# Another third member for the merge chain of a head's last block, and none in the very last unit

### Which function is being tuned?

```
xn = layernorm(x)                                   # x: 2048 tokens x 512
q, k, v = xn @ Wq, xn @ Wk, xn @ Wv                 # 16 query heads, 4 key/value heads, 32 wide
w = softmax(causal(q @ k.T / sqrt(32)))
s = (w @ v) @ Wo
f = xn @ W.T + b + (top-2 gated sum over 8 experts of a rank-16 update)
out = x + s * silu(f)
```

### What does the change do?

In block 3 the third member to be merged is step 7 instead of step 8, so VectorE adds step 8 in place of step 7. In the last unit of the kernel (u = 15) the chain has no third member to be merged: step 4 and step 13 go into step 0, and VectorE adds both 7 and 8.

```diff
-        SUMS = {0: "DDPD", 1: "CDDDDCDD", 2: "CDDDCDDDDCDD", 3: "CDDDCDDDCDDDDCDD"}
+        SUMS = {0: "DDPD", 1: "CDDDDCDD", 2: "CDDDCDDDDCDD", 3: "CDDDCDDCDDDDDCDD"}
+        LAST_SUMS = "CDDDCDDDDDDDDCDD"
+
+        def sums_of(u):
+            return SUMS[u % NB] if u < KV * NB - 1 else LAST_SUMS
+
...
         def steps_with(u, letter):
-            return [k for k in range(NS) if unit(k) == u and SUMS[u % NB][steps[k][2]] == letter]
+            return [k for k in range(NS) if unit(k) == u and sums_of(u)[steps[k][2]] == letter]
```

### Where does the old version spend its time?

One profiled execution on the slowest core, in us unless ns is written; L12 is line 12 of the kernel. 1 busy time (PEld: TensorE's weight loads), 2 busy tenths in 40 slices (PEclk: granted clock), 3 DMA queues, 4 the chain that ended last, 5 costly groups with the idle time before them and its releaser, 6 DMA issues.

```text
span 520.7 us, 11046 instructions
## 1 busy us (share of the span) xinstructions
PE 500.7 (96%) x4462; PEld 282.9 (54%) x4462; DVE 349.5 (67%) x456; ACT 341.7 (66%) x582; POOL 128.2 (25%) x129
## 2 busy tenths in 40 slices
PE   7998999999999999999999998999999999979996
PEld 6787888888885433333433433433333333326885
DVE  6566475284244469698669796768796877976454
ACT  3533252342415789898989896988997898983320
POOL 1570000000202230313332203232214223046440
PEclk9899999999998899999999999999999999988999
DMA  7890230320594178369576468675576343773542
GB/s 236 297 349 9 88 115 1 132 70 1 179 217 136 25 160 143 84 120 205 107 150 134 72 133 189 110 134 122 97 148 149 62 72 72 132 175 122 181 163 101
DMA packets 32035, 67.60 MB, mean 130 GB/s; under 512 B 3824, under 2 KB 10992, under 8 KB 30448
## 3 DMA queue, kind: packets, MB, share of 16 engines
q1 hardware_dynamic: 23920, 44.87, 28.8%
q0 software_dynamic: 8064, 22.02, 24.5%
HBM read 29.92 MB, written 14.94 MB: 86 GB/s over the span
## 4 chain that ended last, share of the span: by engine, by line
PE 68%; DVE 14%; ACT 8%; DMA 6%; issue 2%; SPq 0%; DVEq 0%
PE banks L798 16%; PE banks L875 14%; DVE acc L1162 11%; PE banks L730 11%; PE banks L747 10%; PE banks L927 9%; ACT prob L660 7%; DMA prob<-prob 5%; PE banks L895 3%; PE banks L700 2%; DMA g_all<-in_wq 1%; PE banks L890 1%; PE banks L716 1%; DVE meanvar L977 1%; DVE stats L970 0%
## 5 line engine op out<-in xcount | busy, mean ns | idle before, releaser
L660 ACT ACTIVATE prob<-banks 128x512 f32<-128x512 f32 (+3 forms) x432 | 263.2, 797 | 35.2 <-PE banks L798 35.2
L1162 DVE TENSOR_TENSOR acc<-acc,prob 128x2048 f32<-128x2048 f32 (+2 forms) x88 | 164.0, 1864 | 11.4 <-POOL prob L565 1.2
L875 PE MATMUL banks<-prob,v_all 128*32 128x512 f32 (+3 forms) x1280 | 147.6, 544 | 0.0
L798 PEld LDWEIGHTS banks<-q_stack,k_stack 32*128 32x128 f32 x1920 | 81.5, 184 | 113.9 <-ACT prob L660 94.0
L798 PE MATMUL banks<-q_stack,k_stack 32*128 32x512 f32 (+3 forms) x1920 | 142.8, 394 | 0.5 <-ACT prob L660 0.4
L565 POOL TENSOR_SCALAR_AFFINE_SELECT prob<-prob 128x512 f32<-128x512 f32 x64 | 56.7, 904 | 151.0 <-ACT prob L660 151.0
L875 PEld LDWEIGHTS banks<-prob,v_all 128*32 128x32 f32 x1280 | 27.2, 108 | 50.6 <-ACT prob L660 35.9
L1162 DVE TENSOR_TENSOR acc<-prob 128x2048 f32<-128x2048 f32 (+1 forms) x16 | 34.5, 2158 | 29.6 <-ACT prob L660 29.6
L556 POOL DMA_DIRECT2D prob<-prob x24 | 25.9, 1078 | 83.0 <-ACT prob L660 68.2
L1169 DVE STREAM_TRANSPOSE sumT<-banks 128x512 f32<-128x512 f32 x16 | 11.5, 717 | 28.1 <-PE banks L895 28.1
L747 PE MATMUL banks<-wT_h,xT_h 128*128 128x512 f32 x64 | 25.9, 404 | 0.0
(11 more groups left out here) (145 smaller groups left out, 610.2 us busy)
## 6 DMA issues: line engine op xcount, KB each, us to landing
prob<-prob POOLq DMA_DIRECT2D x12, 1024.0 KB, 8.0
prob<-prob POOLq DMA_DIRECT2D x12, 768.0 KB, 7.2
k_stack<-k_scr SPq DMA_DIRECT2D x64, 128.0 KB, 5.4
q_stack<-q_scr SPq DMA_DIRECT2D x32, 256.0 KB, 5.6
x_re<-in_x SPq DMA_DIRECT2D x4, 1024.0 KB, 5.9
out<-o_st SPq DMA_DIRECT2D x16, 256.0 KB, 2.0
x_all<-in_x SPq DMA_DIRECT2D x3, 1024.0 KB, 13.9
x_all<-in_x SPq DMA_DIRECT2D x4, 256.0 KB, 3.7
```

The lines of the kernel that those rows point to most:

```text
L660: a(prob[slot_of[m]][:, g0:g1, c:TB], banks[:, b:b + g1 - g0, c:TB], ACT.Exp, scale=SCALE).then_inc(S["exp_done"], 1)
L798: return mm_(to, k_stack[rows, k_slot, s, col:col + P], q_stack[rows, q_slot, m, q0:TB], start=start, stop=stop, skip_group_check=True)
L875: last = mm_(y_bank[g * D:(g + 1) * D, q0:TB], v_all[:, i, h * D:(h + 1) * D], p[:, g, c0:c0 + TB - q0], start=(i == 0), stop=last_of_unit(k))
L1162: v.tensor_tensor(to[:, :, q0:TB], before[:, :, q0:TB], p[:, :, c0:c0 + TB - q0], ALU.add).then_inc(S["added"], 1)
```

### How long did it take before?

| what | us |
|---|---|
| time, median of 3 runs | 520.34 (520.17 to 521.13) |
| the profiled execution's own time | 522.32 |
| its span | 520.7 |
| TensorE matmul busy | 500.7 (96%) |
| VectorE busy | 349.5 (67%) |
| ScalarE busy | 341.7 (66%) |
| GpSimd busy | 128.2 (25%) |

### Faster or slower?

New time over old: 1.0089, so slower.

The changed kernel took 526.0 us (median of 4 runs, 525.21 to 527.45) beside 520.59 us before (4 runs): a ratio of 1.0089, 95% interval 1.0055 to 1.0123. It is slower, and outside the forecast range: the medians lie 5.4 us apart (4.6 us by the ratio) where 1.5 us was forecast.

What follows compares the result with a forecast made beforehand. TensorE and ScalarE were taken to pace a head's last block, TensorE waiting at its end for merge and add. A late restart (+0.8 us) and half clock (0.7 us) made about 1.5 us: 521.8 us, 8 in 10 between 519.8 and 522.9.

Steps and rivals of the forecast that it cites:

- Heads 0 to 2 count nothing: Merges in heads 0 to 2: the third still waits for the second's landing, so step 7 gains nothing; counted as nothing.
- The extra add ends late, and GpSimd lengthens it: Last unit, VectorE: one more add of 2.36 us, plus 0.7 us because GpSimd's subtraction and VectorE's adds exclude each other.
- The output stage starts only 0.8 us later: End of last unit: the receiver's matmuls move into idle time, the accumulator's start later by +0.8 us, output following.
- The clock: Start of output stage: full clock returns about 2.6 us later; about 0.9 us more at half speed costs some 0.7 us.

### Why was the prediction right in direction and wrong in size?

The main cause of the loss: in the last unit the dropped merge was replaced by one more full VectorE add, and VectorE's adds had ended only half a microsecond ahead of that merge. TensorE's last wait ended 2.8 us later, counted from VectorE's transpose of the 15th unit's sum (31.79 us instead of 29.03), and the output stage began 2.3 us later. In the profile before, the chain of work that ended last has the merge's transfer (start us, us) landing at 466.62 us; the adds had ended at 466.18:

```profile
458.37 8.25 DMA prob<-prob
```

With the shorter last chain alone the kernel was slower by 0.53% (0.26 to 0.81); with the exchange of step 8 for step 7 alone it was the same (ratio 0.9989, 0.9960 to 1.0018); with step 8 of the last unit summed on TensorE, so that neither merge nor extra add was left, the loss was gone (0.9984, 0.9953 to 1.0014).

**Heads 0 to 2 count nothing: right.** The prediction said that the third merge waits for the landing of the second, so that an earlier step does not send it earlier. In head 1 the two issues stayed 9.66 us apart (9.67 before), and 9.68 in the run with the exchange alone.

**The extra add ends late, and GpSimd lengthens it: right.** One more add of 2.36 us plus 0.7 us for GpSimd was the forecast, which put TensorE's restart 2.6 us after the old one (2.5 by its own terms); it came 2.76 us later against the transpose. The add took 3.17 us; with GpSimd's subtractions taken away it took 2.29 us. The two engines did not share: GpSimd's first two subtractions took 3.19 and 3.31 us beside the adds, the next two 2.50 us together behind them. The Trainium skill's page "SBUF — State Buffer", section "SBUF: two separate sides", says that a VectorE operation with two SBUF inputs and a GpSimd operation that reads SBUF take a shared port pair for a whole instruction each, the other blocking fully; these figures agree.

**The output stage starts only 0.8 us later: this step failed.** The prediction let the output projection follow the last ones-matmuls, as in the profile before, where the gap was 0.49 us. Taking the receiver's eight matmuls out from between the wait and the output stage should then have won back most of the late restart. The accumulator's matmuls did start only 1.1 us later, near the 0.8 of the prediction, but the gap behind them grew from 0.49 to 1.73 us: the first output matmul comes 3.6 to 4.1 us after the release of TensorE's last wait, whether 16 matmuls at half clock fill that time (4.14 us before), 8 at half clock (3.67) or 8 at full clock (3.99, with step 8 on TensorE). Fewer matmuls only made the idle gap longer, 1.66 to 2.92 us; more do count, as with 24 at full clock it was 5.23 us. So +2.3 us stand where the prediction had +0.8. GpSimd's low parts, which the trace names for the gap in three kernels, are not its cause: the first output matmul needs only the first of the four, which in the changed kernel was there 5.9 us before it, and with none of them made by GpSimd the gap was 2.38 us.

What fills those 3.6 to 4.1 us was not isolated. The output stage lies in the program behind the branch that holds the attention in two variants, the second never taken. In all eight traces (before, the changed kernel twice and five variants) the instruction queue q8 moved nothing in the 8 us ahead of the release, and then one block of 0.02 MB: about 1.0 us after the release where 8 matmuls followed, 1.3 and 1.55 us after it where 16 did. With 24, in the kernel that keeps TensorE busy with fillers, there were two blocks, at 0.9 and 1.4 us. In the seven traces with one block the first output matmul came 2.5 to 3.0 us behind it. These are the DMA queues that moved anything in the changed kernel (packets, MB, share of 16 engines), first from 460 to 468.9 us, then from 468.9 to 470 us:

```profile
q1 hardware_dynamic: 526, 1.04, 33.6%
...
q8 instruction: 1, 0.02, 6.2%
```

That fits code loaded only once TensorE gets past its wait. The Trainium skill's page "Runtime: NRT & Kernel Launch", section "Instruction fetch mechanics", says that a taken branch out of the loaded window stops an engine until the target's page is fetched. No kernel here was run without the branch, and the profile does not say whose block it was, so this cause is argued and not shown.

**The clock: right in kind, this term failed in size.** The prediction let the clock return as much later as TensorE restarts, 2.6 us, took 0.9 us more of the output stage at half clock (0.5 of full, the 1.2 GHz level) and gave 0.7 us for it. That sum is itself off: an output matmul comes every 0.43 us at half clock and every 0.23 us at full, so 0.9 us at half clock cost some 0.4 us. In the two traces of the changed kernel the clock returned 6.2 and 6.4 us later, counted from the 15th unit's transpose, the half-clock stretch of the output stage was 5.5 and 5.4 us instead of 1.5, and the stage 1.9 and 1.75 us longer. When filler matmuls kept TensorE busy through the wait, the clock stayed at full and the output stage was 2.55 us shorter than in the changed kernel, so the cost is the clock's. But how much of it the change brings is not settled: with the shorter last chain alone, whose end is the same code, the stretch was 3.0 us, and with the exchange of step 8 for step 7 alone, whose end is that of before, 3.9 us. The profile before, with 1.5 us, was the shortest of all but the kernel that kept TensorE busy. Beside it the output stage was 0.7 us (shorter last chain alone) to 1.9 us longer; beside the trace with the exchange alone, from 0.4 us shorter to 0.8 us longer.

**The sum.** Against the one trace before, the later start (2.3 and 2.6 us) and the longer output stage (1.9 and 1.75 us) make 4.2 and 4.3 us in the changed kernel's two traces, where the prediction had 0.8 and 0.7. With the shorter last chain alone they make 2.2 and 0.7 us, and its median lay 3.0 us above before. The changed kernel's two medians were 5.4 and 4.2 us above before (by the ratios 0.89% and 0.71%, 4.6 and 3.7 us). In its first trace 1.4 us more came from head 1, where the clock fell in a 2.03 us wait, while a wait of 2.11 us had left it at full before; in the second trace that stretch was 31.61 us against 32.12 before, so it is not lost in every execution of the changed kernel.

### What carries over to other kernels?

When work is moved off one of two paths that end together, read when the other one ends: here the merge landed at 466.6 us and the adds at 466.2, so 2.4 us of extra add could only end behind it. Before a shorter queue of work is counted as a gain, ask whether the stage behind it follows the work or the release of the wait; several traces with different amounts of work between the two tell it. And the clock of a stage that starts behind such a wait varied here between executions, from 1.5 to 5.5 us at half clock, so a term for it needs a range, not a value.

### What did the runs show of the hardware?

- A releaser named in a trace may be a bystander: GpSimd's low part was named for gaps of 1.7 to 2.9 us that stayed, as "issue", when GpSimd did not make it.
- The time from the release of TensorE's last wait in attention to the first matmul of the output stage was 3.59 to 4.14 us in seven traces, and 5.23 us in the trace with 24 matmuls in between. A first block of 0.02 MB on the instruction queue q8 came 0.9 to 1.55 us after the release in all eight, and none on that queue in the 8 us before it.
- Waits of 2.0 to 2.1 us in head 1 left the clock at 1.0 before and lowered it to 0.5 in the changed kernel's first trace (L895's eight matmuls took 1.94 us instead of 1.06); the half-clock stretch at the start of the output stage lay anywhere between 1.5 and 5.5 us, but for the kernel that kept TensorE busy, which had none.
